# Padded operands for the first two units' added maxima, and the second norm of two batches on another engine

**Trace summary.** The page is one execution under the profiler, slowest core; times in us unless marked ns, Lnnn a source line. Parts: engine busy times, 40 slices in busy tenths (PEclk is TensorE's granted clock), DMA queues, the critical chain, the costliest instruction groups (busy, mean ns, idle before and its releaser), DMA issues.

```text
span 195.6 us, 4159 instructions
## 1 busy us (share of the span) xinstructions
PE 167.3 (86%) x1562; PEld 114.8 (59%) x1565; DVE 117.1 (60%) x308; ACT 82.9 (42%) x164; POOL 75.0 (38%) x131
## 2 busy tenths in 40 slices
PE   6899999899899889978958996758399899999960
PEld 2588877566577757756737552334166567776540
DVE  3574777886878699963425339971046355615553
ACT  2145453555364954587754248451114323323110
POOL 1567591536365763584710202767320300000000
PEclk9999999999999999999988999996669999999997
DMA  6907989993569926999686781437825492000005
GB/s 186 307 16 182 195 203 211 221 216 70 204 177 407 320 112 232 343 333 297 241 265 211 226 216 27 121 90 188 254 68 172 105 240 79 3 0 3 0 3 214
DMA packets 16921, 34.03 MB, mean 174 GB/s; under 512 B 2788, under 2 KB 11140, under 8 KB 16900
## 3 DMA queue, kind: packets, MB, share of 16 engines
q1 hardware_dynamic: 15700, 30.60, 54.7%
q0 software_dynamic: 768, 2.62, 4.9%
q10 hardware_dynamic: 432, 0.52, 0.8%
HBM read 23.92 MB, written 2.36 MB: 134 GB/s over the span
## 4 chain that ended last, share of the span: by engine, by line
PE 56%; DVE 15%; ACT 7%; issue 6%; DMA 5%; POOL 5%; another core or an unknown queue 3%; SPq 0%; DVEq 0%; POOLq 0%; ACTq 0%
PE pair L1128 11%; PE pair L803 7%; PE pair L1119 5%; PE pair L1196 5%; DVE nm L1283 4%; PE pair L850 3%; PE pair L915 3%; PE pair L888 3%; PE pair L847 3%; PE pair L925 2%; PE pair L941 2%; PE pair L959 2%; DMA b_qk<-in_bqk 2%; PE pair L815 2%
## 5 line engine op out<-in xcount | busy, mean ns | idle before, releaser
L1283 DVE TENSOR_REDUCE nm<-pair 128x2 f32<-128x512 f32 (+1 forms) x48 | 31.8, 686 | 10.2 <-PE pair L850 10.0
L1128 PE MATMUL pair<-y,onehot 128*128 128x256 bf16 x204 | 28.7, 286 | 5.1 <-issue 3.6
L646 ACT ACTIVATE pt<-pair 128x1024 f32<-128x1024 f32 x24 | 24.3, 1020 | 10.3 <-PE pair L888 5.7
L515 POOL TENSOR_SCALAR_AFFINE_SELECT pt<-pt 128x512 f32<-128x512 f32 (+1 forms) x24 | 19.0, 790 | 22.8 <-ACT pt L646 22.7
L1128 PEld LDWEIGHTS pair<-y,onehot 128*128 128x128 bf16 x204 | 19.6, 102 | 12.2 <-issue 8.5
L589 POOL DMA_INDIRECT grow<-xrow,tok_i x16 | 15.7, 983 | 16.8 <-DVE gate L1442 11.2
L1449 DVE SCALAR_TENSOR_TENSOR yr<-pair,gate,y 128x256 f32<-128x256 f32 x16 | 7.0, 480 | 22.9 <-ACT y L776 21.0
L850 PE MATMUL pair<-pack 96*128 96x256 bf16 (+1 forms) x128 | 18.1, 245 | 0.0
L776 ACT ACTIVATE y<-pair,gate 128x256 bf16<-128x256 f32 x16 | 6.7, 471 | 26.2 <-PE pair L1196 26.2
L847 PE MATMUL pair<-causal,id 128*128 128x256 bf16 (+1 forms) x48 | 15.0, 312 | 1.6 <-DVE nm L1283 1.3
L803 PE MATMUL pair<-xnt,w_qk 128*128 128x256 f32 x64 | 15.0, 385 | 0.3 <-ACT xnt L614 0.3
(11 more groups left out here) (149 smaller groups left out, 285.0 us busy)
## 6 DMA issues: line engine op xcount, KB each, us to landing
w<-in_w SPq DMA_DIRECT2D x16, 768.0 KB, 5.9
w<-in_w SPq DMA_DIRECT2D x16, 384.0 KB, 6.3
pack<-spl SPq DMA_DIRECT2D x16, 256.0 KB
pack<-spl SPq DMA_DIRECT2D x16, 128.0 KB
x_sb<-in_x SPq DMA_DIRECT2D x4, 256.0 KB, 4.5
x_tok<-x_sb SPq DMA_DIRECT2D x32, 32.0 KB
xrow<-rows SPq DMA_DIRECT2D x3, 320.0 KB, 2.7
w_qk<-in_wqk SPq DMA_DIRECT2D x1, 512.0 KB, 3.8
```

The source lines that it names most:

```text
L515: pool.affine_select(out=v, in_=v, compare_op=ALU.is_ge, fill=0.0, base=0, pattern=[[0, 4 if j < 2 else 8], [1, P]], channel_multiplier=-1)\
L646: act.activation(pt[:, n % (2 * STP), :], ps[1 + n % 2][:, :], ACT.Exp).then_inc(exp_done, 1)
L1128: mm = pe.matmul(bank(t // 2)[:, (t % 2) * C:(t % 2 + 1) * C], onehot[:, g % 4, t * P:(t + 1) * P], y3[:, g % 4, n, :], start=False, stop= ...
L1283: dve.tensor_reduce(nm[:, u % 2, qt, h0:h0 + nh], bank(p % 2).rearrange("q (h k) -> q h k", k=w), AX.X, ALU.max, negate=True).then_inc(max ...
```

**Old kernel.**

| what | value |
|---|---|
| median of 3 runs | 196.98 us (196.96 to 198.27) |
| the profiled execution | 197.44 us, its span 195.6 us |
| busy share of the span | PE 86%, DVE 60%, ACT 42%, POOL 38% |
| chain of work that ended last, by engine | PE 56%, DVE 15%, ACT 7%, issue 6%, DMA 5%, POOL 5% |
| granted PE clock, 28 to 80 us and 110 to 130 us | 1.00 of full |
| granted PE clock, 97.8 to 107.6 us (two of the 40 slices) | 8 tenths |
| granted PE clock, 130 to 135 us and 135 to 140 us | 0.68 and 0.84 |
| longest single piece of the chain | 6.83 us from 134.44 us, "another core or an unknown queue" |

**Task.**

```python
# layernorm(x) = (x - mean) / sqrt(var + 1e-5), over the last axis
q, k, v = split(layernorm(x) @ w_attn + b_attn)                # 16 heads
att = softmax(where(causal, q @ k^T / 4, -inf))                # 256 x 256 for each head
x = x + (att @ v) @ w_proj + b_proj
tok = layernorm(x)                                             # the second norm
logits = tok @ router_w.T                                      # 64 experts
wts, idx = top_k(softmax(logits), 8); wts = wts / sum(wts)
xg = the first 32 tokens of each expert, in the order of the tokens
h = silu(xg @ w1) * (xg @ v1); y = h @ w2                      # 96 wide inside
x = x + scatter_add(y * wts)
```

**Change tried.** The first two units' split maxima go into a zeroed tile (`spread`, later filled for another use), with 16 of 128 columns written, so that the transpose, the copy and the added matmuls have 128 rows instead of 16; `head_rows` has 128 rows too, of which those past 16 are zero. One memset on POOL is new (128 x 512 bf16). For batches 2 and 3 POOL makes no `nbias`, and the normed rows are written by DVE with the mean and `rstd`, in place of ACT with `nbias` and `rstd`; batches 0 and 1 stay on ACT.

```diff
-        head_rows = sb("head_rows", [2 * HG, HG], BF16)
+        head_rows = sb("head_rows", [P, HG], BF16)
...
-        nmp = sb("nmp", [P, 2, HT, 2, HG], BF16)
-        nmt = sb("nmt", [2 * HG, 2, T], BF16)
+        nmp = sb("nmp", [P, 2, HT, 2 * HG], BF16)
+        nmt = sb("nmt", [P, 2, T], BF16)
...
+        def parts_of(u):
+            if u < BY_MATMUL:
+                return spread[:, HT * u:HT * (u + 1), :]
+            return nmp[:, u % 2, :, :]
...
                 pow_rstd(b, var2_ready, rstd2_ready)
+                if b >= B - 2:
+                    return
                 pool.wait_ge(rstd2_ready, b + 1)
...
             pow_rstd(2, var_ready, rstd_ready)
+            pool.memset(spread[:, 0:BY_MATMUL * HT, :], 0.0).then_inc(nmp_zero, 1)
             link(pool.memset(head_rows[:, :], 0.0))
...
                 elif part == 1:
+                    pool.wait_ge(misc_ps, MISC["negmax", BY_MATMUL - 1] + 1)
                     link(pool.memset(spread[:, :, :], 0.0))
...
-                act.activation(nmt[:, u % 2, :], misc[0:2 * HG, 0:P].bitcast(BF16), ACT.Copy).then_inc(misc_free, 1)
+                r = P if u < BY_MATMUL else 2 * HG
+                act.activation(nmt[0:r, u % 2, :], misc[0:r, 0:P].bitcast(BF16), ACT.Copy).then_inc(misc_free, 1)
...
             router_exps(B - 3)
-            norm2(B - 2)
             copy_yv(NU - 2)
...
             router_exps(B - 2)
-            norm2(B - 1)
             copy_xn2(B - 1)
...
-                o = misc[0:2 * HG, 0:P].bitcast(BF16)
+                r = P if u < BY_MATMUL else 2 * HG
+                o = misc[0:r, 0:P].bitcast(BF16)
                 for t in range(HT):
-                    mm = pe.transpose(o[:, t * P:(t + 1) * P],
-                                      nmp[:, u % 2, t, :, :].rearrange("p a h -> p (a h)"), id16[:, :])
+                    mm = pe.transpose(o[:, t * P:(t + 1) * P], parts_of(u)[:, t, :], id16[:, :])
...
-                        mm = pe.matmul(o[:, i * w:(i + 1) * w], head_rows[:, h:h + 1].to_broadcast([2 * HG, P]),
+                        mm = pe.matmul(o[:, i * w:(i + 1) * w], head_rows[:, h:h + 1].to_broadcast([P, P]),
                                        nmt[:, u % 2, lo:T], start=False, stop=True, skip_group_check=True)
...
-                link(dve.tensor_copy(nmp[:, u % 2, :, 0, :], nm[:, u % 2, :, :]))
-                dve.tensor_tensor(nmp[:, u % 2, :, 1, :], nm[:, u % 2, :, :], nmp[:, u % 2, :, 0, :],
-                                  ALU.subtract).then_inc(nmp_ready, 1)
+                high, low = parts_of(u)[:, :, 0:HG], parts_of(u)[:, :, HG:2 * HG]
+                if u == 0:
+                    dve.wait_ge(nmp_zero, 1)
+                link(dve.tensor_copy(high, nm[:, u % 2, :, :]))
+                dve.tensor_tensor(low, nm[:, u % 2, :, :], high, ALU.subtract).then_inc(nmp_ready, 1)
...
+            def norm2(b):
+                dve.wait_ge(rstd2_ready, b + 1)
+                for t in range(HT):
+                    dve.tensor_scalar(rows[:, t * B + b, 0:C], x_sb[:, t * B + b, :], mv[:, b, t, 0:1],
+                                      rstd[:, b, t:t + 1], ALU.subtract, ALU.mult).then_inc(xn2_ready, 1)
...
             expert_weights(B - 3)
+            norm2(B - 2)
             over_sums(NU - 2)
...
             residual(B - 1)
+            norm2(B - 1)
             choose(B - 1)
```

More of the change, by code:

```diff
@@ L250, in build @@
         ones_ready, slotc_ready = sem("ones_ready"), sem("slotc_ready")
-        nbias_ready = sem("nbias_ready")
+        nbias_ready, nmp_zero = sem("nbias_ready"), sem("nmp_zero")
         v_ones, id_ready, attn_const, moe_const = sem("v_ones"), sem("id_ready"), sem("attn_const"), sem("moe_const")
@@ L401, in _ @@
                     sp.wait_ge(misc_free, MISC["negmax", u] + 1)
-                    sp.dma_start(pack[u // 2][KP:KP + 2, :, 0, u % 2, :], nmt[:, u % 2, :])\
+                    sp.dma_start(pack[u // 2][KP:KP + 2, :, 0, u % 2, :], nmt[0:2 * HG, u % 2, :])\
                       .then_inc(negrow_in[u % 2], 16)
```

**Predicted.** PE was taken to bound the kernel between 28 and 80 us, and the chain through POOL and ACT the attention's end. Terms 2.0 + 0.3 + 0.4 = 2.7 us, less 0.2, gave 194.5 us, range 192.7 to 196.8 us.

**After the run.** Run time went down by 2.2%.

Over ten runs of each the changed kernel took 193.19 us (median) against 198.13 us; the ratio is 0.9779, 95% interval 0.9743 to 0.9815, some 4.4 us. The ratio is that of the means (193.24 and 197.61 us) without the runs, one after and three before, that came out over 1.5% above the fastest of their kernel, so it differs a little from that of the medians. Its profiled execution took 192.94 us with a span of 191.1 us (before: 197.44 and 195.6 us), so the two traces differ by the same 4.5 us and can be read against each other.

What follows compares the result with a forecast made beforehand.

Steps and rivals of the forecast that it cites:

- The way and the place: End of the attention: the chain through POOL's `nbias`, ACT's norm and the queued copies of `yv` gets shorter; 2.7 us.
- the wait for batch 2: End of the attention: without PE's 2.36 us idle, batch 2's normed rows start at about 99.1 instead of 101.17 us; 2.0 us.
- the clock: PE's slices of 8 tenths lie around the idle time before the transposes of `yv`; part comes back without it, 0.3 us.
- batch 3's norm: End of the attention: the engines save more, but PE's fillers in front leave only 0.41 us of idle; 0.4 us.
- the padding: Between 28 and 80 us, where PE bounds: 128-row matmuls take as long as 16-row ones; worth nothing, within 0.3 us.
- stream the same columns: Padded matmuls, 28 to 80 us: 16-row ones take 247 ns at the median, and 128 rows were expected to take the same.
- What lies behind: After the attention: the expert groups shift as a whole, since they wait for the list of tokens; 0.2 us taken off.
- waits that return: A deduction of 0.2 us from the summed gain of 2.7 us.
- The way to a slower kernel: Expert stage begins earlier, the 6.83 us piece from 134.44 grows, the clock stays low longer; 200.0 us, slower by over 1% 0.08.

**Why the prediction was right, and where its terms were off.**

The forecast was 194.5 us, with 192.7 to 196.8 us; measured were 193.19 us. The way and the place were right, and so was the wait for batch 2; the clock and batch 3's norm came out larger than forecast, and the padding had been put at nothing.

The size was not right: a gain of 2.5 us was forecast and 4.4 us were measured. That the time still lies in the range owes something to luck. The forecast was taken from 196.98 us for the kernel before (three runs), and over ten runs that kernel took 198.13 us; the measured ratio on 196.98 us gives 192.6 us, just below the range.

The main cause is the second norm of batches 2 and 3, taken off ACT: done alone, without the padding, it measured 0.9807 of the time before (0.9694 to 0.992), 3.8 us, where the whole change gives 4.4 us. In the traces the stretch of PE from unit 6's matmuls with the values to batch 3's first rank matmul shrank from 21.38 to 17.38 us by it. The parts:

- **The wait for batch 2, forecast at 2.0 us, measured at 1.93, with 0.35 us more behind it.** PE had stood idle for 2.36 us before the transposes of `yv`, because ACT sat in the norm of batch 2 (and waited for POOL's bias in it) before it copied `yv`. The forecast had DVE's normed rows at about 99.1 us; with both norms moved and no padding PE takes them at 99.08 us. Counted from unit 6's first matmul with the values, PE came to these rows after 5.86 us before (95.14 to 101.00) and after 3.93 us with only batch 2's norm moved (96.69 to 100.62). With only this norm moved the whole stretch was 3.36 us shorter; less the 1.08 us of the clock, below, that leaves 2.28 us. The 0.35 us beyond 1.93 fit the wait for ACT's second copy of `yv`: where the idle time was filled with useless matmuls and the clock stayed up, PE waited 0.31 us for it.
- **Why the norm held PE up.** DVE took 0.74 us for the two tiles against 1.09 us on ACT, but the greater part is the queue: with the norm left on ACT and only the copy of `yv` put ahead of it, the stretch was 2.42 us shorter, the clock's part included. Of the 0.94 us that batch 2's norm on DVE gives beyond that, ACT's slower norm (0.35 us) and POOL's two operations for the bias (0.53 us from the first's start to the second's end) would make 0.88; no run separates them.
- **The clock, forecast at 0.3 us, measured at 1.08.** This is a mis-sized term. After the 2.36 us of idle time PE's granted clock fell to 0.50 (1.2 of 2.4 GHz) until about 104.5 us, and the router's eight matmuls took 1.62 us instead of 1.10. With nothing moved and the idle time filled with ten useless matmuls the clock stayed at 1.00 and the stretch fell from 21.38 to 20.30 us. The time of that kernel, 0.9968 (0.9923 to 1.0013), is not clear of no change, so the size rests on its trace. The forecast had read only "8 tenths" in two slices of the page, which is the mean over 9.8 us; the granted clock in half microseconds shows half the clock for over 3 us, and the durations of the same matmuls at both clocks give the price. The Trainium skill's page "TensorE: Matmul & The Clock Gate", in Part 1, gives the clock gate two states, half and full; the trace agrees (0.50 from 101.5 to 104.5 us, 1.00 before 101 us and from 105 us).
- **Batch 3's norm, forecast at 0.4 us, measured at 0.64.** That the fillers in front of its transposes cap the gain, though ACT and POOL lose more work than that, was right. The size was read from the idle time of 0.41 us, which counts from the modelled end of the last filler; without the wait the transposes start before that end. From the first filler to the transposes PE took 1.92 us with batch 2's norm alone on DVE (108.59 to 110.51) and 1.34 us with both there (107.05 to 108.39): 0.58 of the 0.64 us.
- **The padding, forecast at nothing within 0.3 us, measured at 0.9 us** in its own stretch, from the first transposes of the maxima to the first matmul with the values. Here a step failed: that the padded matmuls "stream the same columns", and "so this part is worth nothing". It compared durations, and those are indeed equal (medians 247 and 246 ns for 16 and 128 rows). But each step from a 96-row to a 16-row operand, and each from there to a 128-row one, took PE about 0.1 us more between the starts: 0.53 and 0.54 us for groups that take 0.44 and 0.44 us with 128 rows. With six such groups the sum is near 1.2 us, of which waits for DVE took back some (0.40 us behind the first group became 0.69): the stretch fell from 12.94 to 12.01 us, in the whole change as with the padding alone, which measured 0.992 of the time before (0.9863 to 0.9977). Padded only to 64 rows the stretch stayed at 12.98 us and the time at 1.0006 (0.9952 to 1.006). So it is the change between 96 or 128 rows and 16 or 64 that costs, not the number of rows. The Trainium skill's page "TensorEngine Tiling (Array Packing)", under Key Properties, says that changing the tiling mode drains TensorE. A cost of 0.10 us a change fits that, but this kernel asks for no tiling, and whether its short operands bring such a change of mode no run here shows. Of the 0.9 us the trace still shows 0.81 us at the first matmuls with the values of unit 6 (95.14 against 94.33 us).
- **What lies behind.** The expert groups were forecast to shift as a whole, which they did, and 0.2 us was taken off for waits that return. From batch 3's first rank matmul to the end were 79.08 us before (195.6 - 116.52) and 79.38 after (191.1 - 111.72). The sum in the traces: 0.81 + (21.38 - 17.39) - 0.30 = 4.5 us, the difference of the two spans. In the traces of the other kernels this last stretch took between 78.4 and 79.7 us, so the 0.3 us is within what changes from trace to trace, and waits that return are not shown.
- **The way to a slower kernel,** that the unexplained 6.83 us from 134.44 us on would grow when reached earlier and the low clock there last longer, did not come. With both norms moved alone it is there at 130.48 us with 6.80 us, and between 6.77 and 6.83 us in the kernel before and five others, which reach it at different times. The changed kernel's own chain does not go through it: the one piece of this name there takes 1.80 us, and from 130 to 150 us its granted clock is 0.83 against 0.74 before. The piece in the chain of both norms alone on DVE, and that of the changed kernel:

```profile
130.48 6.80 another core or an unknown queue
```

```profile
149.19 1.80 another core or an unknown queue
```

What that piece is stays open; it was not tried. The intervals of the times are 1.4 to 4.5 us wide, so terms below about a microsecond rest on the traces, and a single trace can have the clock fall elsewhere too, as with batch 2's norm alone on DVE, where it was at 0.50 from 88 to 90 us.

**What to carry to other kernels.**

Where an engine's instructions go in order, ask first what stands before the one that PE waits for: exchanging two calls on ACT made PE's stretch 2.42 us shorter here, more than half of the 4.0 us that another engine for the two norms gave (in the times 2.1 and 3.8 us). An idle time of PE is paid twice if the clock falls after it, so price both, the idle time and the same matmuls at the lower clock behind it. And price matmuls from start to start, not by their durations: operands of different heights in turn can cost time that no row's duration shows, and an idle time in a row, counted from a modelled end, can be shorter than what its removal gives.

**What the runs showed of the hardware that was not expected.**

- Going from operands of 96 rows to 16 or 64 rows, and from those to 128, cost PE 0.10 us each time; between 96 and 128 rows nothing (start to start, 0.54 against 0.44 us for four matmuls of 256 columns).
- A transpose whose operand has 16 columns shows it too: two of them and the step to the next matmul took 0.21 us (33.49 to 33.70 us), with 128 columns 0.12 us (33.57 to 33.69 us).
- PE's clock fell to 0.50 after an idle time of 2.35 or 2.36 us in three traces and stayed at 1.00 after one of 1.29 us in one, each at the same group of transposes, behind unit 6's matmuls with the values.
